# An eight-stage hybrid network: norms without the zero products between their steps on TensorE

## What was changed

The fills of `norm` (0, 2, 3 and 2 products, at four places) and that of `norm_spread` (3 products) are left out, with the constants that held their number. All other fills stay.

```diff
-        FILL_X, FILL_SQUARE, FILL_INVERSE, FILL_SCALE = 0, 2, 3, 2
...
             def norm_spread(n=0):
-                fill(FILL_INVERSE)
                 pe.wait_ge(*due("inverse_ready", n + 1))
...
             def norm(kind):
 
-                fill(FILL_X)
                 mm(mi[:, :], center[:, :], xT[:, :]).then_inc(sig["centered"], 1)
-                fill(FILL_SQUARE)
                 pe.wait_ge(*due("ln_squared", 1))
                 for t in range(NT):
                     m = mm(cx[:, t:t + 1], sq[:, t * P:(t + 1) * P], mean_all[:, 0:1])
                 m.then_inc(sig["ln_var"], 1)
-                fill(FILL_INVERSE)
                 pe.wait_ge(*due("ln_inverse_ready", 1))
                 for t in range(NT):
                     m = mm(mi[:, t * P:(t + 1) * P], ln_y[:, t:t + 1].broadcast_to([P, P]), ident[:, :])
                 m.then_inc(sig["ln_rstd"], 1)
-                fill(FILL_SCALE)
                 pe.wait_ge(*due("ln_done", 1))
```

## The program it belongs to

```python
def _layernorm(x, axis=-1, eps=1e-05):
    m = jnp.mean(x, axis=axis, keepdims=True)
    v = jnp.var(x, axis=axis, keepdims=True)
    return (x - m) / jnp.sqrt(v + eps)
...
# x: 8 x 512 x 128, one row of 512 x 128 for each core
x = x + delta_attention(_layernorm(x), ...)      # delta
x = x + ffn(_layernorm(x), ...)                  # ffn0: attention, rmsnorm, experts, rmsnorm
x = x + causal_attention(_layernorm(x), ...)     # causal
x = x + ffn(_layernorm(x), ...)                  # ffn1
x = x + banded_attention(_layernorm(x), ...)     # band
x = x + expert_ffn(_layernorm(x), ...)           # moe0
x = x + window_attention(_layernorm(x), ...)     # window
x = x + expert_ffn(_layernorm(x), ...)           # moe1
```

## The kernel as it stood

| what | value |
|---|---|
| time, median of 3 runs | 989.81 us (988.56 to 991.29) |
| time of the profiled execution | 989.88 us, span 988.0 us |
| PE busy | 872.1 us, 88% |
| DVE busy | 457.9 us, 46% |
| ACT busy | 324.0 us, 33% |
| chain that ended last | PE 66%, DVE 11%, issue 5%, ACT 4% |
| products from zeros | 247, 62.0 us busy, 354 ns of one |
| granted clock, cores 0 to 7 | 0.872 to 0.887 |

### One profiled run, no edit

The page is one execution under the profiler, slowest core; times in us unless marked ns, Lnnn a source line. Parts: engine busy times, 40 slices in busy tenths (PEclk is TensorE's granted clock), DMA queues, the critical chain, the costliest instruction groups (busy, mean ns, idle before and its releaser), DMA issues.

```text
span 988.0 us, 10305 instructions; the slowest of 8 cores (978.8 to 988.0 us)
## 1 busy us (share of the span) xinstructions
PE 872.1 (88%) x3983; PEld 481.7 (49%) x3983; DVE 457.9 (46%) x899; ACT 324.0 (33%) x488; POOL 96.6 (10%) x112
## 2 busy tenths in 40 slices
PE   5788889838999898999899979799899989888998
PEld 2577754423454434565345443476444445543443
DVE  1165533263874353762387435363343236744322
ACT  1353202201456202443245620444311235434021
POOL 0064500020000001000000000100100032100000
PEclk7877955866999797998699979899799997779999
DMA  7930000000000000000000000200000000000000
GB/s 190 263 107 1 2 0 1 1 0 0 1 1 1 1 0 1 1 1 1 0 1 1 1 1 0 86 1 1 0 1 0 1 0 1 2 1 0 1 0 11
DMA packets 10550, 16.83 MB, mean 17 GB/s; under 512 B 4034, under 2 KB 7108, under 8 KB 9988
## 3 DMA queue, kind: packets, MB, share of 16 engines
q1 hardware_dynamic: 10500, 16.16, 5.7%
HBM read 15.89 MB, written 0.26 MB: 16 GB/s over the span
## 4 chain that ended last, share of the span: by engine, by line
PE 66%; DVE 11%; issue 5%; ACT 4%; POOL 1%; POOLq 0%; ACTq 0%; DVEq 0%; PEldq 0%
PE banks L644 64%; DVE work L1592 4%; ACT work L2030 1%; ACT L2030 1%; POOL work L2405 1%; PE banks L748 1%; DVE hT L1470 0%; DVE delta L1922 0%; ACT sq L2030 0%; POOLq L607 0%; PE banks L914 0%; ACT km L2030 0%; DVE work L1802 0%; PE banks L1039 0%; DVE qs L1585 0%
## 5 line engine op out<-in xcount | busy, mean ns | idle before, releaser
L2030 ACT ACTIVATE work<-banks 128x512 f32<-128x512 f32 (+8 forms) x266 | 176.0, 680 | 303.7 <-PE banks L644 296.8
L644 PE MATMUL banks<-work,weights 128*128 128x512 f32 (+3 forms) x440 | 218.7, 626 | 7.1 <-DVE work L1802 2.3
L644 PE MATMUL banks<-delta 128*128 128x128 f32 (+7 forms) x700 | 120.7, 359 | 19.8 <-DVE delta L1922 5.9
L644 PEld LDWEIGHTS banks<-work,weights 128*128 128x128 f32 (+2 forms) x440 | 82.8, 198 | 108.9 <-issue 92.4
L1592 DVE TENSOR_REDUCE work<-banks 128x1 f32<-128x512 f32 (+3 forms) x192 | 113.3, 620 | 33.1 <-PE banks L644 32.4
L644 PEld LDWEIGHTS banks<-delta 128*128 128x128 f32 (+2 forms) x700 | 91.1, 223 | 48.3 <-issue 27.9
L644 PE MATMUL banks<-km,qs 128*128 128x512 f32 (+5 forms) x224 | 94.2, 449 | 7.8 <-DVE work L1592 2.7
L1860 DVE TENSOR_TENSOR work<-work,banks 128x512 f32<-128x512 f32 x64 | 44.0, 688 | 100.5 <-ACT work L2030 76.9
L644 PE MATMUL banks<-hT,weights 128*128 128x512 f32 x156 | 81.2, 629 | 3.2 <-ACT work L2030 2.4
L644 PE MATMUL banks<-qa,km 128*128 128x512 f32 (+5 forms) x256 | 72.2, 375 | 0.4
L644 PE MATMUL banks<-work 128*32 128x512 f32 (+8 forms) x778 | 69.7, 417 | 2.7 <-ACT work L2030 2.5
(11 more groups left out here) (249 smaller groups left out, 879.2 us busy)
## 6 DMA issues: line engine op xcount, KB each, us to landing
weights<-in_mo_gate SPq DMA_DIRECT2D x1, 2048.0 KB
weights<-in_mo_up SPq DMA_DIRECT2D x1, 2048.0 KB
weights<-in_mo_down SPq DMA_DIRECT2D x1, 2048.0 KB, 8.3
weights<-in_ff_w SPq DMA_DIRECT2D x1, 1024.0 KB
delta<-in_de_taps SPq DMA_DIRECT2D x1, 768.0 KB, 6.6
delta<-in_levels SPq DMA_DIRECT2D x1, 320.0 KB, 5.9
delta<-in_band_qk SPq DMA_DIRECT2D x1, 320.0 KB
delta<-in_band_kq SPq DMA_DIRECT2D x1, 320.0 KB
```

What stands on the lines that cost most here:

```text
L644: return pe.matmul(o, lhsT, rhs, start=start, stop=stop, skip_group_check=True)
L2030: return act.activation(o, i, fn, **k)
```

## A guess before measuring

Norms were taken as bound by a TensorE, ScalarE and VectorE chain, their cost set by the granted clock. Losses 9 + 2 + 2 = 13 us, about 8 staying after discounts: 998 us, between 989 and 1010, slower by over 0.3% at 0.72.

## Measured

New time over old: 1.0073, so slower.

| | before | after |
|---|---|---|
| time, median of 6 runs | 989.93 us | 997.39 us |
| ratio | | 1.0073, 95% interval 1.0047 to 1.0100 |
| profiled execution | 989.88 us, span 988.0 us | 994.89 us, span 993.1 us |
| spans of the eight cores | 978.8 to 988.0 us | 985.9 to 993.1 us |
| granted clock, cores 0 to 7 | 0.872 to 0.887 | 0.868 to 0.877 |

The kernel is slower by 0.73%. One run of the six stood at 1036.59 us with one die at a clock of 0.815 to 0.845 and is left out of the ratio (the median of the other five is 996.68 us), and in the experiment with zero products only ahead of window three of four runs, at 1009.43 to 1013.57 us, are left out for the same reason.

The account below looks back on a forecast made before the run.

Parts of the forecast that it names:

- 13 us of loss: Sum over the stage norms: 9 for window, moe1 and band, 2 for moe0, 2 for causal and ffn1.
- 1.8 us at most given back by the freed TensorE: All twelve norms: zero products hold each spread by 0.15 us at most, so removal returns 1.8 us at most.
- 3 us for moe1: Norm ahead of moe1: holds the full clock through the norm before, so losing it costs 3 us.
- 2 us for moe0: Norm ahead of moe0: clock starts at 0.50 and rises near the norm's end; loss of 2 us.
- 3 us for band: Norm ahead of band: counted among those that hold or get back the clock; loss of 3 us.
- 1 us each for causal and ffn1: Norms ahead of causal and ffn1: low clock ending just behind the norm would end later; 1 us loss each.
- nothing for ffn0's norm: Norm ahead of ffn0: the prediction's list of losses by norm gives it no term.
- nothing for the norms inside ffn: Four norms inside the two ffn stages, holding 12 of the zero products: removal costs nothing there.
- 3 us of loss for window: Norm ahead of window: counted among those that hold or get back the clock; loss of 3 us.
- about 5 us taken off: Discount on the summed loss: part hidden as moe's first products wait for ScalarE, part of the 1.8 us; about 8 stay.
- The other side of the prediction: Norms: real products hold the clock alone, the change only removes small holds, time 988.0 us; no chance of its own.

## Review

### Why the prediction was right in its sum, and where its steps missed

**Main cause.** The kernel is slower because TensorE spends more of its time at the lower of its two clock levels: 251.8 us of each core's span for 235.6, and in the six stages that lose 31 us more, about 122 for 91, which cost them 8.8 us. That time follows the work of the zero products in the eight stage norms. With all 68 products left in their places but cut from 512 columns to 4, the kernel took 996.58 us with 252.9 us at the low clock, as with none of them (997.39 us; before 989.93). With those of the stage norms kept and only the 12 inside the ffn stages taken away it took 989.79 us.

**The mechanism, predicted and found.** It was forecast that the products cost next to nothing and carry the clock. In moe1's norm the clock falls between the sum and the spread once they are gone; the spread takes 2.08 us for 1.16, the norm 7.17 for 6.24, and moe's first sixteen dense products end 11.25 us after the first product behind the norm in place of 9.48. Ahead of moe0 on core 1, where the norm is mostly at the low clock anyway, it takes 8.76 us either way, but the clock rises later, in moe0's own products. With the products put back ahead of the two moe stages alone, moe1 was at 101.2 us again (103.7 without) and moe0 at 100.6 (102.1). The Trainium skill ("TensorE: Matmul & The Clock Gate", What's actually happening) says that the throttled state is the default and activity releases it; the kernel with the 4-column products agrees.

**The size, right by cancellation.** The forecast was 998 us, the measured median 997.39. The sum behind it was 13 us of loss, less about 5. The measured sum, as a mean of the cores of one execution each, is 8.8 us of loss in six stages and 0.6 in the first stage (which varied by 1.8 us among kernels with no pattern), less 2.7 in the window stage. Term by term:

- "1.8 us at most given back by the freed TensorE": in size right, nothing ahead of moe0 and 0.1 us ahead of causal (8.85 to 8.75 on core 1).
- 3 us for moe1: 1.9 as a mean. On core 1 it is 2.7, and 3.9 before what ScalarE hides. The clock was said to hold through this norm before; it did on five cores, and on the other three the spread already took 1.93 to 2.03 us, so that they had less to lose.
- 2 us for moe0: 1.0.
- 3 us for band, as a norm that holds or gets back the clock: 0.8, mis-sized. On seven of eight cores sum and spread ran at the low clock before as well (1.87 and 2.08 us). The norm takes 7.89 us as a mean before and 8.75 after, which is the whole loss.
- 1 us each for causal and ffn1: 2.0 and 2.0, too small by half. In causal the loss is that of four cores on which the clock used to come back early (88.4 to 89.8 us before, all eight 92.4 to 92.7 after); on core 0 its clock was 0.77 and 1.00 in the first two stretches of 8 us, and 0.50 and 0.62 after.
- nothing for ffn0's norm: 1.1, a term that was forgotten.
- nothing for the norms inside ffn: wrong too, to the good side. Without their 12 products alone the mean span of the cores was 3.9 us shorter (978.3 for 982.2), and the six stages took 671.1 us for 674.6. From there, taking away the other 56 as well made the six stages 12.2 us longer, so that the 8.8 us are a balance of the two.
- 3 us of loss for window: it gained 2.7. This is the step that failed in sign.
- about 5 us taken off, mostly because ScalarE would hide part of the loss in the moe stages: it does, but by 1.2 us in each on core 1, where TensorE's wait of 1.19 us for ScalarE is used up. These 2.4 us are half of the discount; the window gain filled the place of the rest.

**Window.** The failed step was to price each norm for its own stage only. Window's own norm does lose: 6.4 us before on every core, 7.3 after on every core. With the zero products gone ahead of window alone, window took 87.1 us for 84.9. With them kept ahead of window alone it took 80.3 us, for 82.2 with none anywhere. So the products of the other norms cost window 4.6 to 4.9 us, from one execution of each of four kernels. What differs in it is the clock only: on single cores it takes 78.0 us at a mean clock of 0.96, 82.5 at 0.90, 87.3 at 0.80 and 90.9 at 0.76, with the busy time of the other engines within 0.2 us. Its low stretches come and go with what ran before; how, is open.

**The other side of the prediction**, that the norms' real products hold the clock by themselves (988.0 us), is refuted by the moe1 norm, where TensorE was never idle for longer than 1.33 us and the clock fell.

**Price of low time.** In the six stages 31 us more of it cost 8.8 us, 0.28 us for each; over the seven stages behind the first, all eight kernels lie within 1.0 us of a line with 0.32. The Trainium skill ("TensorE: Matmul & The Clock Gate", Terms) puts the penalty at the throttled time times one minus the clock share, half of it at this level; an estimate by that page is 15.5 us for the 31. The trace is below that. A part of the difference is low time that falls where TensorE would wait anyway, as in the 1.19 us above.

### What to carry to other kernels

In a chain of short steps over several engines, ask of filler work on TensorE what it does to the granted clock of the dense products behind it, not only whether it delays its own step: here 56 products that held up their norms by 0.1 us at most were worth 12.2 us in six stages, and 12 others of the same kind, inside the ffn stages, cost time. Count a change of the clock for every stage behind it as well, and compare kernels by the time at the low clock, stage by stage and over all cores, since one stage took 82.6 or 87.3 us by core in the same execution. Where the metric is the slowest core, look at the mean of the cores too: the kernel with zero products ahead of the moe stages alone had the time of before (ratio 1.0003), but its cores took 3.6 us more on average. A total that agrees with a forecast or with the kernel before proves no step: the kernel with only the 24 products between sum and spread kept its time (990.77 us) although its norm ahead of moe1 ran at the low clock.

### What was not expected of the hardware

- The clock fell although TensorE was idle for no more than 1.33 us at a time (busy 2.44 of 4 us in the window before, and 2.25 of 4 in the one where it fell; core 1, norm ahead of moe1). With the zero products it was busy 3.03 of 4 us in that norm and kept the clock on this core and four others; on three it fell all the same, within the spread.
- Taking the 12 products out of the inner ffn norms shortened the kernel a little (ratio 0.9979, 0.9959 to 0.9999) and its cores by 3.9 us on average, with 224.8 us at the low clock for 235.6: more filler isn't always better, even for the clock.
- The same stage (window) of the kernel before took 82.6 us on four cores and 87.0 to 87.3 on the other four of one execution, with 23.1 us or about 34.9 us at the low clock.
